# Attention's first score maxima taken between the matmuls of the value product, one spare bank per head

## The chip, the cores and the metric

One core of one Trainium2 chip runs the whole program. The metric is device time in microseconds, the median of several executions. One further execution was recorded by the profiler; all rows below are from that one. Engines in the rows: PE is TensorE's matmul, PEld its weight load, DVE is VectorE, ACT is ScalarE, POOL is GpSimd.

## The reference

Four blocks follow one another on 1250 rows of 768 numbers: two graph convolutions, a transformer block, a graph attention block and a mixture of experts. The change lies in the transformer block:

```python
xa = _ln(x, ln1_g, ln1_b)
q = (xa @ wq.T + bq).reshape(B, N, HEADS, HD).transpose(0, 2, 1, 3)
k = (xa @ wk.T + bk).reshape(B, N, HEADS, HD).transpose(0, 2, 1, 3)
v = (xa @ wv.T + bv).reshape(B, N, HEADS, HD).transpose(0, 2, 1, 3)
s = jax.nn.softmax(jnp.einsum('bhqd,bhkd->bhqk', q, k) / np.float32(np.sqrt(HD)), axis=-1)
o = jnp.einsum('bhqk,bhkd->bhqd', s, v).transpose(0, 2, 1, 3).reshape(B, N, DIM)
```

There are 12 heads of 64 numbers. The softmax needs the largest score of each row before it can exponentiate.

## The kernel before, in words

Each engine has its own program, written out by hand, and semaphores order them; nothing is scheduled automatically. The 1250 tokens are 10 tiles of 125 (`TT`, `TL`); 12 heads are 6 pairs of heads, one head on partitions 0 to 63, the other on 64 to 127.

The stage in question has three parts. First come the projections to queries and keys (the `qk` jobs, L581), which ScalarE moves out of PSUM.

Second comes the **value product**, `half_rows` (L649): for each of 10 token tiles two halves of 384 columns, each half 6 matmuls over the 768 inputs with all 128 rows of the array, 20 halves in all. The halves go round six PSUM banks (`job_banks`). VectorE adds the bias to each half as it writes it to SBUF (`value_half`, L1642), and after each second half updates one tile of the residual (`bias_masked`, L1648). The two `outer` weight pieces of the product lie in `ystage` and `hstage`.

Third come the **first scores**: for the first pair of heads, before attention's main loop can start, the scores of all 1250 queries against all keys are computed in 30 steps (10 token tiles by 3 groups of 417 keys, `query_scores`, L888), and VectorE takes the maximum of each row (`maximum`, L1659). A step is two matmuls, one per head, with 64 rows of the array each, and two maxima. The scores go to three pairs of `job_banks` in turn (`turn_bank`). After steps 11 and 20 VectorE splits the maxima of four and of three token tiles into three bf16 parts (`split_peaks`, L1667 to L1673); after steps 14 and 23 TensorE turns these into rows (`turn_peaks`, L897) and VectorE copies them to `peak_rows` (L1684). The third group is split and turned in the main loop.

Then the main loop begins with `key_scores` (L922, L926). In it the scores of the next pair (L888 again), key scores and the mixing of the values (`mix_values`, L939, 125 rows of the array and 64 columns per head) alternate.

Two more names: `free_turn` is TensorE's wait until the maximum that last read a bank is done. `bias_out` (on ScalarE) moves the row of the output bias and the masks out of the two `unit_bank`s and raises `bias_rows` to 3. A matmul in f32 shows as two records on PE in the rows, so a half of the product is 12 records.

Of the kernel before, what the change touches and what calls it, by code (L numbers as in the profile page):

```python
# [18 lines left out]
BF16 = mybir.dt.bfloat16  # L19
# [8 lines left out]
N = 1250  # L28
# [203 lines left out]
def build(nc, A, out):  # L232
    ctx = ExitStack()
    with ctx:
# [334 lines left out]
        def _(pe):  # L569
# [70 lines left out]

            def half_rows(kts, f, weights, name, loads):

                for t in range(TT):
                    for c in range(2):
                        bank = tile_bank()
                        if t == 0 and c == 0:
                            pe.wait_ge(S[f"{name}_in"], 16 * loads)
                        for k in range(kts):
                            mm = nc.tensor.matmul(bank[0:TL, 0:D // 2], f[:, k, tok(t)], weights(k, c * (D // 2)), start=(k == 0),  # L649
                                                  stop=(k == kts - 1))  # L650
                        mm.then_inc(S["tile_done"], 1)
                pe.wait_ge(S["tile_used"], tiles[0])

# [174 lines left out]
            if BLOCKS > 1:  # L828
# [38 lines left out]
                mm.then_inc(S["bias_turned"], 1)  # L867
                E.wait_all_out()
                half_rows(KD, f0, outer_w, "wqkv", 2 * KD)

                def turn_bank(u, ahead):

                    return (4, 0, 2)[u % 3] if ahead else 4

                def free_turn(u, h, ahead):

                    if u - 1 - 2 * ahead >= 0:
                        pe.wait_ge(S["turn_used"], 2 * (u - 1 - 2 * ahead) + h + 1)  # L880

                def query_scores(hp, i, u, ahead=False):

                    t, c = divmod(i, 3)
                    for h in range(2):
                        mine = slice(h * HD, h * HD + HD)
                        free_turn(u, h, ahead)
                        nc.tensor.matmul(banks[0:TL, turn_bank(u, ahead) + h, 0:CW], f1[mine, hp, tok(t)],  # L888
                                         rk[mine, hp, EVEN[c]:EVEN[c] + CW], start=True, stop=True).then_inc(S["turn_done"], 1)

                def turn_peaks(b, u, ahead=False):

                    g, n = PEAKS[b]
                    free_turn(u, 1, ahead)
                    pe.wait_ge(S["peak_split"], len(peak_turns) + 1)
                    for j in range(n):
                        mm = nc.tensor.matmul(banks[:, turn_bank(u, ahead), j * TL:(j + 1) * TL], parts[:, j, :], ident_b,  # L897
                                              start=True, stop=True)
                    mm.then_inc(S["turn_done"], 2)
                    peak_turns.append(u)  # L900

                def sum_masses(q, u):

                    free_turn(u, 1, False)
# [37 lines left out]

                pe.wait_ge(S["bias_rows"], 3)
                u, peak_turns = 0, []
                for i in range(STEPS):
                    query_scores(0, i, u, True)
                    u += 1
                    if i in (14, 23):
                        turn_peaks(i // 9 - 1, u, True)
                        u += 1  # L950
                pe.wait_ge(S["turn_used"], 2 * u)
# [395 lines left out]
        def _(dve):  # L1347
# [226 lines left out]
            if BLOCKS > 1:  # L1574
# [61 lines left out]

                dve.wait_ge(S["x_saved"], 16)
                dve.wait_ge(S["bias_rows"], 2)

                def value_half(t, c, bank, at):  # L1640

                    return V.tensor_tensor(xt[:, t, at], bank, v_row[:, at], ALU.add)  # L1642

                def bias_masked(t):

                    if t == 0:
                        dve.wait_ge(S["bias_rows"], 3)
                    V.scalar_tensor_tensor(t0[:, t, :], o_row, keep[:, 0, t:t + 1], t0[:, t, :], ALU.mult, ALU.add)  # L1648

                take_halves(value_half, bias_masked)  # L1650

                turn = [0]

                def maximum(i, bank=4):

                    t, c = divmod(i, 3)
                    for h in range(2):
                        dve.wait_ge(S["turn_done"], 2 * turn[0] + h + 1)
                        V.tensor_reduce(peaks[:, t, h, c:c + 1], banks[0:TL, bank + h, 0:CW], AX.X, ALU.max).then_inc(S["turn_used"], 1)  # L1659
                    turn[0] += 1  # L1660
# [17 lines left out]

                def peaks_turned(b, hp, bank=4):
# [4 lines left out]
                    V.tensor_copy(peak_rows[hp % 2][:, g * TL:(g + n) * TL], banks[:, bank, 0:n * TL]).then_inc(S["turn_used"], 2)  # L1684

# [17 lines left out]

                V.memset(zs[:, 0:1], 0.0)
# [4 lines left out]
                for t in E.TO:  # L1709
                    t.wait(dve)  # L1710
                for i in range(STEPS):
                    maximum(i, (4, 0, 2)[turn[0] % 3])
                    if i in (11, 20):
                        for k in range(5):
                            split_peaks(i // 9 - 1, k)
                    if i in (14, 23):
                        peaks_turned(i // 9 - 1, 0, (4, 0, 2)[turn[0] % 3])
                for first in range(0, HP * STEPS, GROUP):
# [413 lines left out]
```

## Time and profile before

| what | us |
|---|---|
| median of 3 runs | 3012.85 (3010.19 to 3015.22) |
| the profiled execution's own time | 3016.29 |
| its span, first to last instruction | 3014.6 |
| PE busy in the span | 2671.1 (89%) |
| DVE busy in the span | 1079.1 (36%) |

The profiled execution lies 3.4 us above the median, so a difference worked out from its rows is applied to the median. Busy shares are means over all stages; the stage of the change is about 114 us of the 3014.6.

### The profile page before, as it was taken

The page shows a single profiled execution, that of the slowest core. Times are in us where ns is not written, and L with a number is a line of the kernel's source. Part 1 is how long each engine was busy: PE and PEld are TensorE (multiplying, and loading weights), DVE is VectorE, ACT ScalarE, POOL GpSimd, SP SyncE. Part 2 cuts the span into 40 slices and gives each one's busy share as a digit, 9 for nine tenths or more (in the row PEclk, how much of TensorE's full clock was granted, in tenths as well). Part 3 has the DMA queues.
Part 4 walks back from the last instruction along what each step waited for, and adds up shares of the span by engine and source line. Part 5 has one row for each costly group of instructions (what it writes and reads, how often), then busy time and mean ns, then how long its engine had stood idle before and what let it go on. Part 6 is the DMA issues. An engine that isn't in the chain of part 4 may idle for free.

```text
span 3014.6 us, 35708 instructions
## 1 busy us (share of the span) xinstructions
PE 2671.1 (89%) x13396; PEld 1653.9 (55%) x13397; DVE 1079.1 (36%) x2213; ACT 526.6 (17%) x900; POOL 383.6 (13%) x290
## 2 busy tenths in 40 slices
PE   5778998999999999998999999999997799999970
PEld 5565745555544444445555655545554577777750
DVE  7788032000276655623232283137113300000006
ACT  0211103111013333321110131013002011111111
POOL 0000000000036666650000000000000000000012
PEclk7998999999999999999999799999998899999995
DMA  2001102200000001030011100000005420133234
GB/s 74 1 1 33 31 11 65 63 32 21 1 1 1 1 1 32 1 78 0 16 52 74 42 16 16 0 5 26 0 22 192 158 115 31 37 125 137 87 123 145
DMA packets 43535, 140.73 MB, mean 47 GB/s; under 512 B 8040, under 2 KB 28003, under 8 KB 40575
## 3 DMA queue, kind: packets, MB, share of 16 engines
q1 hardware_dynamic: 31984, 88.68, 8.2%
q0 software_dynamic: 11456, 50.77, 5.7%
q8 instruction: 62, 1.02, 0.1%
q14 instruction: 33, 0.27, 0.0%
HBM read 115.32 MB, written 25.66 MB: 47 GB/s over the span
## 4 chain that ended last, share of the span: by engine, by line
PE 74%; DVE 12%; issue 7%; DVEq 3%; ACT 2%; POOL 1%; DMA 1%; ACTq 0%; POOLq 0%; SPq 0%
PE job_banks L581 25%; PE job_banks L649 9%; PE job_banks L1078 9%; PE job_banks L1089 8%; PE job_banks L888 4%; PE job_banks L922 4%; PE unit_bank L939 4%; PE job_banks L813 1%; DVE R L1659 1%; DVE hstage L1515 1%; PE job_banks L624 1%; PE job_banks L758 1%; PE job_banks L926 1%; DVE hstage L1811 1%; DVE hstage L1809 1%
## 5 line engine op out<-in xcount | busy, mean ns | idle before, releaser
L581 PE MATMUL job_banks<-F,weights 128*128 128x417 f32 (+1 forms) x1488 | 535.1, 521 | 13.5 <-DVE F L1590 5.0
L581 PEld LDWEIGHTS job_banks<-F,weights 128*128 128x128 f32 x1488 | 284.9, 193 | 254.7 <-issue 254.6
L581 PE MATMUL job_banks<-R,hstage 125*128 125x417 f32 (+1 forms) x720 | 255.0, 515 | 3.9 <-DVE hstage L1789 3.9
L1659 DVE TENSOR_REDUCE R<-job_banks 125x1 f32<-125x417 f32 x360 | 194.0, 586 | 146.3 <-PE job_banks L888 145.7
L758 PE MATMUL job_banks<-hstage 125*128 125x100 bf16 x2160 | 151.6, 231 | 62.2 <-DVE hstage L1515 56.9
L581 PEld LDWEIGHTS job_banks<-R,hstage 125*128 125x128 f32 x720 | 136.3, 190 | 119.9 <-issue 119.9
L888 PE MATMUL job_banks<-R,F 64*125 64x417 f32 x720 | 168.2, 543 | 23.3 <-DVE R L1692 11.0
L758 PEld LDWEIGHTS job_banks<-hstage 125*128 125x128 bf16 x2160 | 122.7, 111 | 87.1 <-DVE hstage L1515 86.7
L1078 PE MATMUL job_banks<-kstage,R 128*128 128x128 f32 x1344 | 157.2, 280 | 8.8 <-issue 7.7
L1078 PEld LDWEIGHTS job_banks<-kstage,R 128*128 128x128 f32 x1344 | 156.4, 197 | 13.7 <-issue 9.5
L922 PE MATMUL job_banks<-F,R 64*125 64x417 f32 x720 | 157.6, 514 | 1.4 <-DVE R L1659 1.4
L1089 PE MATMUL job_banks<-R,weights 128*128 128x384 f32 x448 | 148.2, 489 | 10.4 <-ACT weights L1115 10.4
L1115 ACT ACTIVATE F<-job_banks 125x250 f32<-125x250 f32 (+3 forms) x142 | 79.5, 568 | 373.2 <-PE job_banks L763 207.1
L1513 DVE TENSOR_SCALAR hstage<-iota,F 125x1250 bf16<-125x1250 f16 x216 | 118.1, 547 | 52.6 <-PE job_banks L758 30.4
L1268 ACT ACTIVATE ystage<-job_banks 125x834 f32<-125x834 f32 x90 | 77.9, 866 | 263.1 <-PE job_banks L926 262.6
L649 PE MATMUL job_banks<-hstage,F 128*125 128x384 f32 x360 | 122.9, 486 | 0.7 <-issue 0.7
L1089 PEld LDWEIGHTS job_banks<-R,weights 128*128 128x128 f32 x448 | 84.0, 190 | 69.4 <-ACT weights L1115 13.7
L1078 PE MATMUL job_banks<-kstage,F 128*128 128x128 f32 x960 | 112.5, 280 | 7.8 <-issue 7.8
L1952 DVE COPY kstage<-job_banks 128x512 f32<-128x512 f32 x25 | 17.3, 692 | 284.8 <-PE job_banks L1060 284.8
L888 PEld LDWEIGHTS job_banks<-R,F 64*125 64x125 f32 x720 | 67.8, 185 | 93.0 <-DVE R L1659 42.1
L1078 PEld LDWEIGHTS job_banks<-kstage,F 128*128 128x128 f32 x960 | 111.7, 197 | 11.8 <-issue 10.2
L1089 PE MATMUL job_banks<-F,weights 128*128 128x384 f32 x320 | 105.9, 489 | 7.4 <-ACT weights L1115 7.4
(346 smaller groups left out, 3136.5 us busy)
## 6 DMA issues: line engine op xcount, KB each, us to landing
R<-in_down SPq DMA_DIRECT2D x4, 3072.0 KB, 11.2
R<-in_up SPq DMA_DIRECT2D x4, 3072.0 KB, 18.6
F<-in_down SPq DMA_DIRECT2D x4, 3072.0 KB, 10.9
F<-in_up SPq DMA_DIRECT2D x4, 3072.0 KB, 17.7
y_dram<-ystage POOLq DMA_DIRECT2D x24, 384.0 KB, 2.6
weights<-in_wqkv SPq DMA_DIRECT2D x12, 384.0 KB, 2.9
weights<-in_gat_w SPq DMA_DIRECT2D x12, 384.0 KB, 3.0
R<-in_gat_wt POOLq DMA_DIRECT2D x1, 4608.0 KB, 15.8
```

The costliest lines, as they stand in the source:

```text
L581: mm = nc.tensor.matmul(jp[s][0:m, c, 0:n], lhs(s, k), rhs(k, at, n), start=(k == 0), stop=(k == kts - 1))
L649: mm = nc.tensor.matmul(bank[0:TL, 0:D // 2], f[:, k, tok(t)], weights(k, c * (D // 2)), start=(k == 0), stop=(k == kts - 1))
L758: mm = nc.tensor.matmul(sets[b % 2][:, k, 0:4 * PER], hot_src[s][:, k * TL:k * TL + P], hot_dst[s].rearrange("p q d -> p (q d)"), start=Fa ...
L888: nc.tensor.matmul(banks[0:TL, turn_bank(u, ahead) + h, 0:CW], f1[mine, hp, tok(t)], rk[mine, hp, EVEN[c]:EVEN[c] + CW], start=True, stop= ...
L922: nc.tensor.matmul(banks[0:TL, 2 * (n % 2) + h, 0:CW], rk[mine, hp, tok(kt)], f1[mine, hp, qs_], start=True, stop=False)
L939: mm = nc.tensor.matmul(up[q % 2][h * HD:(h + 1) * HD, 0:CW], xt[:, kt, hp * P + h * HD:hp * P + (h + 1) * HD], p_tile[n % HELD][:, h, :], ...
L1078: mm = nc.tensor.matmul(jp[0][:, j // 4, j % 4 * P:(j % 4 + 1) * P], w_down[h][:, bass.ts(j * KD + k, P)], x_feat[:, bass.ts(k, P)], start ...
L1089: mm = nc.tensor.matmul(jp[1][:, c, 0:D // 2], z_feat[:, bass.ts(k, P)], w_up[h][:, bass.ds(k * D + c * (D // 2), D // 2)], start=(k == 0) ...
L1115: return nc.scalar.activation(o, i, func, **kw)
L1268: nc.scalar.activation(p_tile[n % HELD], banks[0:TL, 2 * (n % 2):2 * (n % 2) + 2, 0:CW], ACT.Exp, scale=HD ** -0.5).then_inc(S["exp_done"], 1)
L1513: V.tensor_scalar(hot_src[s][:, 0:N], iota[0:TL, :], srcf[:, bass.ds(e, 1)], None, ALU.is_equal)
L1659: V.tensor_reduce(peaks[:, t, h, c:c + 1], banks[0:TL, bank + h, 0:CW], AX.X, ALU.max).then_inc(S["turn_used"], 1)
```

## The change

The 30 steps of the first scores no longer follow the value product but stand inside it. `half_rows` takes a function `step`, called after the third of the six matmuls in each of the first 10 halves, and after the last matmul of each of the 20 halves, 30 calls in all. VectorE's `take_halves` calls its own `step` (the maxima) at the same places. Since the product goes round all six `job_banks`, the scores go to the two `unit_bank`s instead, one for each head; a head's next scores wait for the maximum of its previous ones. TensorE now waits for `bias_rows` 3 ahead of the product, where it waited behind it, because ScalarE reads the `unit_bank`s until then. `peak_rows` moves from the ends of `ystage` and `hstage`, which hold the product's weights, to the two weight slots. VectorE's four preparations (`parts`, `minus_b`, `ones_64`, `ident_b`) move ahead of the product.

```diff
-        p_tile += [w[0:TL, 0:pw].rearrange("p (h n) -> p h n", h=2) for w in wsl]
-        peak_rows = [f[:, 2 * pw:2 * pw + N // 2].bitcast(BF16) for f in (Y, H)]
+        peak_rows = [w[:, 0:N // 2].bitcast(BF16) for w in wsl]
...
-            def half_rows(kts, f, weights, name, loads):
+            def half_rows(kts, f, weights, name, loads, step=None):
...
                         for k in range(kts):
                             mm = nc.tensor.matmul(bank[0:TL, 0:D // 2], f[:, k, tok(t)], weights(k, c * (D // 2)), start=(k == 0),
                                                   stop=(k == kts - 1))
+                            if step is not None and k == 2 and 2 * t + c < TT:
+                                step()
                         mm.then_inc(S["tile_done"], 1)
+                        if step is not None:
+                            step()
...
-                    return (4, 0, 2)[u % 3] if ahead else 4
+                    return up[h] if ahead else banks[:, 4 + h, :]
...
-                    if u - 1 - 2 * ahead >= 0:
-                        pe.wait_ge(S["turn_used"], 2 * (u - 1 - 2 * ahead) + h + 1)
+                    if u >= 1:
+                        pe.wait_ge(S["turn_used"], 2 * (u - 1) + h + 1)
...
+                def first_scores():
+                    i, u = turns_out
+                    query_scores(0, i, u, True)
+                    if i in (14, 23):
+                        turn_peaks(i // 9 - 1, u + 1, True)
+                    turns_out[:] = [i + 1, u + 1 + (i in (14, 23))]
...
+                E.wait_all_out()
+                pe.wait_ge(S["bias_rows"], 3)
+                half_rows(KD, f0, outer_w, "wqkv", 2 * KD, first_scores)
...
-                pe.wait_ge(S["bias_rows"], 3)
-                u, peak_turns = 0, []
-                for i in range(STEPS):
-                    query_scores(0, i, u, True)
...
-                def take_halves(write, finish):
+                def take_halves(write, finish, step=None):
...
+                            if step is not None and 2 * t + c < TT:
+                                step()
                             dve.wait_ge(S["tile_done"], u + 1)
                             write(t, c, banks[0:TL, u % RING, 0:D // 2], slice(c * (D // 2), (c + 1) * (D // 2))).then_inc(
                                 S["tile_used"], 1)
+                            if step is not None:
+                                step()
```

What stands on TensorE before, from the last half of the product (L649, 128 rows) to the first key scores (L922); L888 are the scores and L897 the turned maxima:

```order
L649 MATMUL job_banks<-hstage,F 125x384 x3
L888 MATMUL job_banks<-R,F 125x417 x30
L897 MATMUL job_banks<-R 128x125 x4
L888 MATMUL job_banks<-R,F 125x417 x18
L897 MATMUL job_banks<-R 128x125 x3
L888 MATMUL job_banks<-R,F 125x417 x12
L922 MATMUL job_banks<-F,R 125x417 x2
```

And in the changed kernel, first at steps 13 to 15 (halves 7 and 8), where L648 is the product:

```order
L888 MATMUL unit_bank<-R,F 125x417 x2
L648 MATMUL job_banks<-ystage,F 125x384 x3
L888 MATMUL unit_bank<-R,F 125x417 x2
L897 MATMUL unit_bank<-R 128x125 x4
L648 MATMUL job_banks<-hstage,F 125x384 x3
L888 MATMUL unit_bank<-R,F 125x417 x2
```

then at the end of the product, where L936 are the key scores:

```order
L648 MATMUL job_banks<-ystage,F 125x384 x3
L648 MATMUL job_banks<-hstage,F 125x384 x3
L888 MATMUL unit_bank<-R,F 125x417 x2
L936 MATMUL job_banks<-F,R 125x417 x2
L940 MATMUL job_banks<-weights,R 125x417 x2
```

The 60 score matmuls stood in three runs behind the product; now each pair stands alone between three or six matmuls of it, and one pair is left behind the last half.

On VectorE before, from the last value halves (L1642) and residual tile (L1648) over the preparations (L1705 to L1708) to the maxima (L1659):

```order
L1642 TENSOR_TENSOR X<-job_banks,kstage 125x384 x2
L1648 SCALAR_TENSOR_TENSOR TC<-R,small,TC 125x768
L1704 MEMSET small 128x1
L1705 MEMSET R 125x256
L1706 MEMSET R 128x125
L1707 MEMSET R 125x64
L1708 CAST R<-ident 125x125
L1659 TENSOR_REDUCE R<-job_banks 125x1 x24
L1667 TENSOR_REDUCE R<-R 125x8
```

and in the changed kernel at the start of the product, where L1660 are the maxima, L1729 the value halves and L1733 the residual tile:

```order
L1710 CAST R<-ident 125x125
L1660 TENSOR_REDUCE R<-unit_bank 125x1 x2
L1729 TENSOR_TENSOR X<-job_banks,kstage 125x384
L1660 TENSOR_REDUCE R<-unit_bank 125x1 x4
L1729 TENSOR_TENSOR X<-job_banks,kstage 125x384
L1660 TENSOR_REDUCE R<-unit_bank 125x1 x2
L1733 SCALAR_TENSOR_TENSOR TC<-R,small,TC 125x768
L1660 TENSOR_REDUCE R<-unit_bank 125x1 x2
```

The maxima stand between the value halves, two per step, and the preparations are ahead of all of them.

## Rows read from the trace of the kernel before

**Rows 1.** Chain that ended last, around the stage: start us, us, what

```profile
751.26 77.61 PE job_banks L649 x240
...
831.12 12.07 DVE R L1659 x24
...
844.47 1.48 DVE R L1659 x4
...
847.43 0.59 DVE ystage L1684
...
861.46 3.59 DVE R L1659 x7
...
865.10 0.97 PE job_banks L922 x4
```

**Rows 2.** Busy time by stretch: product, first scores, a piece of these

```profile
core 0: us, PE busy (x) PEld busy (x) DVE busy (x) ACT busy (x) POOL busy (x), PEclk, DMA share, GB/s
751.19:828.86 77.67, 77.67 (x242) 44.97 (x240) 19.75 (x28) 2.23 (x4) 0.00 (x0) 1.00 0.00 1
828.86:865.09 36.23, 31.39 (x127) 18.36 (x127) 35.38 (x81) 0.00 (x0) 0.00 (x0) 0.95 0.00 0
858.30:861.70 3.40, 3.40 (x12) 2.87 (x12) 3.12 (x7) 0.00 (x0) 0.00 (x0) 0.50 0.00 0
```

**Rows 3.** Timeline at the product's start: start us, us, engine, line, operation

```profile
751.19 2.20 PE L649 MATMUL job_banks<-ystage,F 128*125 128x384 f32 x6
751.30 0.87 ACT L1115 ACTIVATE R<-unit_bank 125x512 f32<-125x512 f32 x2 [1.78 <-PE unit_bank L865]
752.05 0.20 ACT L1115 ACTIVATE small<-unit_bank 125x20 f32<-125x20 f32 x1
```

**Rows 4.** Timeline inside the product, PE and DVE

```profile
755.16 2.10 PE L649 MATMUL job_banks<-ystage,F 128*125 128x384 f32 x6
755.46 0.56 DVE L1642 TENSOR_TENSOR X<-job_banks,kstage 125x384 f32<-125x384 f32 x1 [157.93 <-PE job_banks L649]
757.10 2.10 PE L649 MATMUL job_banks<-hstage,F 128*125 128x384 f32 x6
759.03 2.10 PE L649 MATMUL job_banks<-ystage,F 128*125 128x384 f32 x6
759.83 1.02 DVE L1648 SCALAR_TENSOR_TENSOR TC<-R,small,TC 125x768 f32<-125x768 f32 x1
```

**Rows 5.** Timeline from the product's last matmul to the first scores

```profile
828.37 0.49 PE L649 MATMUL job_banks<-hstage,F 128*125 128x384 f32 x1
828.89 0.56 DVE L1642 TENSOR_TENSOR X<-job_banks,kstage 125x384 f32<-125x384 f32 x1 [3.31 <-PE job_banks L649]
829.51 0.62 PE L888 MATMUL job_banks<-R,F 64*125 64x417 f32 x2 [0.65 <-DVE X L1642]
```

**Rows 6.** Timeline of the main loop: pairs of 64 rows beside 125 rows

```profile
874.31 0.87 PE L888 MATMUL job_banks<-R,F 64*125 64x417 f32 x4
875.10 1.62 PE L939 MATMUL unit_bank<-hstage,X 125*64 125x417 f32 x8
876.66 0.97 PE L888 MATMUL job_banks<-R,F 64*125 64x417 f32 x4
877.46 0.87 PE L922 MATMUL job_banks<-F,R 64*125 64x417 f32 x4
877.72 1.09 DVE L1659 TENSOR_REDUCE R<-job_banks 125x1 f32<-125x417 f32 x2 [1.17 <-PE job_banks L888]
```

**Rows 7.** Timeline of the first convolution: 25 rows (L806) between 128 rows (L800)

```profile
304.87 1.34 PE L800 MATMUL job_banks<-weights,F 128*125 128x256 f32 x5
...
307.13 0.59 PE L800 MATMUL job_banks<-weights,F 128*125 128x256 f32 x2
307.66 0.69 PE L806 MATMUL job_banks<-kstage,TC 25*125 25x256 f32 x2
308.28 0.48 PE L800 MATMUL job_banks<-weights,F 128*125 128x256 f32 x1
```

**Rows 8.** Timeline of the first turned maxima

```profile
845.50 0.39 PE L897 MATMUL job_banks<-R 125*128 125x125 bf16 x4 [1.30 <-DVE R L1659]
```

More of the change, by code:

```diff
@@ L867, in _, with turn_bank, free_turn @@
                 mm.then_inc(S["bias_turned"], 1)
[L868 to L880 removed]
+                turns_out, peak_turns = [0, 0], []
+                def turn_bank(h, ahead):
+                    return up[h] if ahead else banks[:, 4 + h, :]
+                def free_turn(u, h):
+                    if u >= 1:
+                        pe.wait_ge(S["turn_used"], 2 * (u - 1) + h + 1)
                 def query_scores(hp, i, u, ahead=False):
@@ L886, in query_scores @@
                         mine = slice(h * HD, h * HD + HD)
-                        free_turn(u, h, ahead)
-                        nc.tensor.matmul(banks[0:TL, turn_bank(u, ahead) + h, 0:CW], f1[mine, hp, tok(t)],
+                        free_turn(u, h)
+                        nc.tensor.matmul(turn_bank(h, ahead)[0:TL, 0:CW], f1[mine, hp, tok(t)],
                                          rk[mine, hp, EVEN[c]:EVEN[c] + CW], start=True, stop=True).then_inc(S["turn_done"], 1)
@@ L893, in turn_peaks @@
                     g, n = PEAKS[b]
-                    free_turn(u, 1, ahead)
+                    free_turn(u, 1)
                     pe.wait_ge(S["peak_split"], len(peak_turns) + 1)
                     for j in range(n):
-                        mm = nc.tensor.matmul(banks[:, turn_bank(u, ahead), j * TL:(j + 1) * TL], parts[:, j, :], ident_b,
+                        mm = nc.tensor.matmul(turn_bank(0, ahead)[:, j * TL:(j + 1) * TL], parts[:, j, :], ident_b,
                                               start=True, stop=True)
@@ L941, in mix_values @@
                     mm.then_inc(S["mix_done"], 1)
-                pe.wait_ge(S["bias_rows"], 3)
-                u, peak_turns = 0, []
-                for i in range(STEPS):
-                    query_scores(0, i, u, True)
[L947 to L950, printed above, removed]
+                u = turns_out[1]
+                assert turns_out[0] == STEPS
                 pe.wait_ge(S["turn_used"], 2 * u)
@@ L1635, in tile_stats, with turned_bank, maximum @@
                     return stats_of_tile, last
[L1637 to L1650, printed above, removed]
                 turn = [0]
-                def maximum(i, bank=4):
+                def turned_bank(h, ahead):
+                    return up[h] if ahead else banks[:, 4 + h, :]
+                def maximum(i, ahead=False):
                     t, c = divmod(i, 3)
@@ L1658, in maximum @@
                         dve.wait_ge(S["turn_done"], 2 * turn[0] + h + 1)
-                        V.tensor_reduce(peaks[:, t, h, c:c + 1], banks[0:TL, bank + h, 0:CW], AX.X, ALU.max).then_inc(S["turn_used"], 1)
+                        V.tensor_reduce(peaks[:, t, h, c:c + 1], turned_bank(h, ahead)[0:TL, 0:CW], AX.X, ALU.max).then_inc(S["turn_used"], 1)
                     turn[0] += 1
@@ L1677, in split_peaks, with peaks_turned @@
                             i.then_inc(S["peak_split"], 1)
-                def peaks_turned(b, hp, bank=4):
+                def peaks_turned(b, hp, ahead=False):
                     g, n = PEAKS[b]
@@ L1683, in peaks_turned @@
                     dve.wait_ge(S["turn_done"], 2 * turn[0])
-                    V.tensor_copy(peak_rows[hp % 2][:, g * TL:(g + n) * TL], banks[:, bank, 0:n * TL]).then_inc(S["turn_used"], 2)
+                    V.tensor_copy(peak_rows[hp % 2][:, g * TL:(g + n) * TL], turned_bank(0, ahead)[:, 0:n * TL]).then_inc(S["turn_used"], 2)
                 def masses_summed(q):
@@ L1702, in invert @@
                             S["mixed"], 1)
-                V.memset(zs[:, 0:1], 0.0)
+                for t in E.JD:
+                    t.wait(dve)
                 V.memset(parts, 0.0)
@@ L1708, in _, with first_maximum @@
                 then(V.tensor_copy(ident_b, ident[0:TL, 0:TL]))
[L1709 to L1712, printed above, removed]
+                seen = [0]
+                def first_maximum():
+                    i = seen[0]
+                    seen[0] += 1
+                    maximum(i, True)
                     if i in (11, 20):
@@ L1716, in _, with value_half, bias_masked @@
                     if i in (14, 23):
-                        peaks_turned(i // 9 - 1, 0, (4, 0, 2)[turn[0] % 3])
+                        peaks_turned(i // 9 - 1, 0, True)
+                dve.wait_ge(S["x_saved"], 16)
+                dve.wait_ge(S["bias_rows"], 3)
+                def value_half(t, c, bank, at):
+                    return V.tensor_tensor(xt[:, t, at], bank, v_row[:, at], ALU.add)
+                def bias_masked(t):
+                    V.scalar_tensor_tensor(t0[:, t, :], o_row, keep[:, 0, t:t + 1], t0[:, t, :], ALU.mult, ALU.add)
+                take_halves(value_half, bias_masked, first_maximum)
                 for first in range(0, HP * STEPS, GROUP):
```

2 lines of the change are left out of this document (1 added, 1 removed).

## The prediction

> **What bounds it now.** I read the chain that ended last first. Around the stage it is TensorE for the 77.61 us of the value product, then almost only VectorE until the first key scores at 865.10 [rows 1]. The busy times by stretch say the same: in the product PE is busy for all of its 77.67 us and DVE for 19.75; in the first scores DVE is busy for 35.38 of 36.23 us and PE for 31.39, and a busy PE there is partly one that drags on beside waits [rows 2]. So two engines take turns at being the bound. Laid over each other the two parts need 19.75 + 35.38 = 55 us of DVE in a stretch in which TensorE needs over 100: DVE no longer sets the end, and the question is what a pair of score matmuls costs TensorE once nothing hides it.
>
> The zero of the sum is the old stretch from the end of the product's last matmul to the first key score. A product record costs (757.10 - 755.16) / 6 = 0.3225 us, a half 12 of them, 3.87 us [rows 4]. The last starts at 828.37, so TensorE could have gone on at 828.69 [rows 5]; it reached the key scores at 865.10. **Removed: 36.4 us.** Everything below is added to TensorE's path, which is now the only one.
>
> **The start: +1.1.** TensorE's wait for the bias rows now lies ahead of the product. The product began at 751.19; ScalarE starts moving the rows at 751.30, because they are made by the matmuls just ahead of the product, and ends at 752.05 + 0.20 = 752.25 [rows 3]. A semaphore takes about 0.05 us from one engine to the next (861.46 + 3.59 = 865.05, key scores at 865.10) [rows 1]. Nothing else stands on PE ahead of the wait, so it is paid whole: 752.30 against 751.19.
>
> **A pair of scores alone: 0.70.** Both heads use 64 rows of the array each and run side by side: the first two are two records that begin at 829.51 together [rows 5], and in the main loop four records (two heads, two records each) begin at 0.35 intervals, a pair in 0.70: from 876.66 the next pair came after 0.80, of which 0.10 is a first weight load that nothing hid, as the pair's record of 0.97 beside the usual 0.87 shows [rows 6].
>
> **The change of rows, twice per pair: +0.39.** The pair now stands between matmuls that use all 128 rows. No row has 64 rows directly beside 128 rows and 128 columns, but two places come near. In the first convolution one matmul of 25 rows stands after every 12 records of 128 rows. A record there costs (1.34 - 0.48) / 4 = 0.215, as the first of a tile is 0.48 long and each later one ends that much after it; 14 would make 3.01. The tile from 304.87 to 308.28 took 3.41 [rows 7]: 0.40 more, for one change there and back, and no other engine is waited for in it. It splits into a gap before the first record (307.13 + 2 by 0.215 = 307.56, start 307.66) and a first record that is 0.1 longer (0.48 beside 0.59 - 0.215 = 0.375), in both directions. In the main loop, 64 rows give way to 125 rows and 64 columns: the pair from 874.31 is through at 875.01, the next starts at 875.10; its eight records, four by 0.35, would be through at 876.50, and the scores start at 876.66 and lose another 0.10 [rows 6]. There and back that is 0.35, and less only because the narrow weights load faster. So the bounds are 0 (if the weights of either kind could be loaded ahead), 0.35 and 0.40; I take 0.39.
>
> The Trainium skill ("TensorEngine Tiling (Array Packing)", Key Properties) states that a change of tiling mode, and not of the tile alone, drains TensorE, while tiles of one mode load and multiply independently. By that rule 64 rows pay like 25 do, and the sum is the +1.8 below; if only the shape of those two places were at fault it would be -9. The trace's two places agree with the rule.
>
> So a pair costs 1.09 and 30 of them 32.7, nearly what the old stage took with DVE as its bound. **29 pairs inside: +31.6.**
>
> **The last pair: +2.3.** It stands behind the last half: 0.09 for the gap, then its maxima. From the first score record to the first maximum 1.06 (876.66 to 877.72), two maxima 1.09 [rows 6], 0.05 to TensorE. The value half (0.56) runs ahead of the maxima while the scores are made, and the residual tile behind them, where before it also lay beside scores.
>
> **Two turns of the maxima: +3.2.** `turn_peaks` waits for the maxima of the pair just issued. After step 14 the pair begins at S; its maxima end at S + 2.15, the turn begins at S + 2.20 and its four matmuls take 0.39 [rows 8], of which some 0.17 is the last one's way out, as a product record of 0.49 outlasts its pace of 0.32 [rows 4, 5], so 0.22 holds up TensorE. The product goes on at about S + 2.5, where it would have gone on at S + 0.89. In the old stage this wait cost little, as DVE had the maxima of other banks to take; now it is 1.6 each. The copy behind it (0.59) [rows 1] hides behind the next three product matmuls, 1.93 us.
>
> **Costed at nothing.** A bank per head in place of three: the next pair comes 3 us later (1.09 + 1.93), the bank is free 2.2 after the pair began, so 0.8 us spare. DVE's longest detour is after step 11: splitting (1.28, from 843.19 to 844.47) [rows 1] and a residual tile (1.02) [rows 4]. Step 12's maxima then end at S + 5.7 instead of 5.2; step 13 comes at S + 6.0. The preparations move to where DVE waited 157.93 us for the product [rows 4]; without that cover they would cost 0.6. `peak_rows` in the weight slots: SP's next load into these waits for the last mix of attention in both kernels, so no DMA moves. ScalarE and POOL have nothing in this stretch [rows 2].
>
> **Clock.** The old stage had one stretch of 3.40 us at half the granted clock, 1.2 GHz, after TensorE had worked in short pieces; in the product it was full [rows 2]. The new stage keeps TensorE at work throughout, so I expect no such stretch. Its worth is inside the 36.4 already.
>
> **Sum:** 1.1 + 31.6 + 2.3 + 3.2 - 36.4 = **+1.8 us** on the profiled execution's 3016.29. That one lies 3.4 above the median, so the median should go from 3012.85 to 3014.6, no change that can be measured: 0.2% (6 us) is about what runs of this kernel can tell.
>
> **Rivals.**
> *A, the change of rows is free.* Then a pair is 0.70: 29 by 0.70 = 20.3, the last 2.2, the turns 1.75 each; 1.1 + 20.3 + 2.2 + 3.5 - 36.4 = -9.3, 3003.5 us. For it: within one mode the loads do hide, a pair follows a pair at 0.70 [rows 6]. Against it: both places where rows change show the gap, and neither waits for another engine. If half of it went (one direction), -4, still within 0.2%.
> *B, the heads go one after the other.* If the second head's matmuls wait for the first's, each pair costs 0.70 more: +21 in all, 3035 us. For it: in the old stage the pairs mostly ran so, since each head waited for its own maximum, 0.50 apart (12.07 / 24) [rows 1]. Against it: where both banks were free, at 829.51 and 876.66, they ran together [rows 5, 6]. It decides for slower once a pair costs over 1.23.
> *C, the single bank stalls TensorE.* If DVE is later than I have it, 19 pairs that come 3 us after the one before wait for it. It takes a delay of 0.8 + 0.25 us on each to reach 6 us; at 0.5 us of wait each, +11, 3024 us. Against it: DVE has some 3.3 us of work per half of 6 us there.
>
> **Chances.** My forecast (-2 to +5) 0.75, A with its halfway forms 0.14, B 0.05, C 0.06. Only full A goes below -6, so faster by over 0.2%: 0.12; B and C give slower 0.11; within 0.2%: 0.77. The likeliest case's own range is 3010 to 3018. For 8 in 10 I let it reach halfway into A and the small end of C: 3007 to 3019.
>
> **What the next profile would show.** Right: pairs of L888 in which both heads start within 0.01 us, about 1.09 from the last product record's due end to the next one's normal pace; two gaps of some 1.4 us at the turns; the product's first matmul 1.1 us later against the bias matmuls; stage of about 116 us against 113.9; DVE about half idle in it. Wrong: product records that follow scores without a gap (A), score records of two heads 0.35 or more apart (B), idle time of PE before L888 put down to the maxima (C).

## The result and the profile after

| what | before | after |
|---|---|---|
| median of 20 runs each, us | 3013.3 (3009.55 to 3015.59) | 3018.8 (3012.05 to 3025.46) |
| the profiled execution's own time | 3016.29 | 3015.93 |
| its span | 3014.6 | 3013.9 |
| PE busy | 2671.1 | 2667.9 |
| DVE busy | 1079.1 | 1080.5 |

The change makes the kernel slower: the ratio of after to before is 1.0021, 95% interval 1.0014 to 1.0028, and the medians differ by 5.5 us. The forecast was +1.8 and no change that can be measured, so it was wrong. That 3018.8 still lies in its range, 3007 to 3019, is luck: the upper end was meant for rival C, which did not appear. The two profiled executions don't show this by their spans, as one happened to lie above its median and the other below. What can be compared are pieces of them that run the same code. I measure the stage from the first of the 20 matmuls that turn the masks (L865 before, L868 after; they stand just ahead of the product) to the first key score: 115.14 us before, 118.43 after. So **the stage itself costs 3.3 us**, where the prediction had 1.8.

The busy times by stretch, after: the new stage from its first product matmul to its last pair, and its first 3 us (answering to [rows 2]).

```profile
core 0: us, PE busy (x) PEld busy (x) DVE busy (x) ACT busy (x) POOL busy (x), PEclk, DMA share, GB/s
746.30:859.95 113.65, 111.29 (x365) 52.28 (x365) 53.80 (x100) 0.94 (x1) 0.00 (x0) 0.99 0.00 1
746.30:749.30 3.00, 3.00 (x5) 1.77 (x6) 0.00 (x0) 0.94 (x1) 0.00 (x0) 0.50 0.00 0
```

VectorE is now busy for less than half of the stage, as the prediction's first part had it, and TensorE for nearly all. The second row is what it did not have: the product's first 3 us ran at a granted clock of 0.50, which is 1.2 GHz.

The chain of waits of after, at the start, at the two turns, between them and at the end (start us, us, what; answering to [rows 1, 3, 5, 8]):

```profile
743.71 1.26 PE unit_bank L868 x20
...
744.99 0.87 ACT R L1123 x2
...
745.95 0.35 issue
746.30 3.66 PE job_banks L648 x6
749.96 0.90 PE unit_bank L888 x4
750.86 2.13 PE job_banks L648 x6
752.99 0.90 PE unit_bank L888 x4
...
792.36 0.95 PE unit_bank L888 x4
793.31 1.08 DVE R L1660 x2
...
794.44 0.39 PE unit_bank L897 x4
794.83 1.99 PE job_banks L648 x6
796.82 0.90 PE unit_bank L888 x4
...
813.90 0.90 PE unit_bank L888 x4
...
818.87 0.90 PE unit_bank L888 x4
...
828.79 0.95 PE unit_bank L888 x4
...
835.13 0.90 PE unit_bank L888 x4
...
859.95 0.90 PE unit_bank L888 x4
860.85 1.22 issue
862.07 0.97 PE job_banks L936 x4
```

Three things are read from it. From pair to pair it is 752.99 - 749.96 = 3.03 us, and six product records are 6 by 0.3225 = 1.935 [rows 4], so a pair costs 1.095. The first six records took 3.66 where later ones take 2.13. At the turn the next pair comes 796.82 - 792.36 = 4.46 after the one before it, 1.43 later than the usual 3.03.

The timeline of after shows how a pair stands among the product's matmuls (the answer to [rows 4]):

```profile
749.89 0.97 PE L888 MATMUL unit_bank<-R,F 64*125 64x417 f32 x4
750.79 2.20 PE L648 MATMUL job_banks<-hstage,F 128*125 128x384 f32 x6
...
753.82 0.29 PEld L648 LDWEIGHTS job_banks<-ystage,F 128*125 128x125 f32 x2 [0.60 <-DVE X L1729]
753.82 0.59 PE L648 MATMUL job_banks<-ystage,F 128*125 128x384 f32 x1
```

Four records of two heads fit into 0.97 us, as in the main loop: the heads run side by side. The product's first record behind them is 0.59 long where one usually is 0.49: its weight load begins together with it, hidden by nothing.

### The profile page after: what moved, and what is told of

Same layout as the page of the kernel before. It is cut to its first block, busy times and chain, and to the rows that moved or that the text cites. A ratio compares the mean times of both kernels' runs of the same rounds, so it can differ in the third digit from the quotient of the medians.

```text
span 3013.9 us, 35705 instructions
## 1 busy us (share of the span) xinstructions
PE 2667.9 (89%) x13396; PEld 1639.2 (54%) x13397; DVE 1080.5 (36%) x2212; ACT 526.4 (17%) x900; POOL 384.5 (13%) x290
## 4 chain that ended last, share of the span: by engine, by line
PE 75%; DVE 11%; issue 7%; DVEq 3%; ACT 2%; POOL 1%; DMA 1%; ACTq 0%; POOLq 0%; SPq 0%
PE job_banks L580 26%; PE job_banks L648 9%; PE job_banks L1086 9%; PE job_banks L1097 8%; PE job_banks L936 4%; PE unit_bank L953 4%; PE job_banks L888 4%; PE job_banks L816 1%; DVE hstage L1523 1%; PE job_banks L623 1%; PE job_banks L940 1%; PE job_banks L761 1%; DVE hstage L1828 1%; DVE hstage L1830 1%; PE job_banks L803 1%
## 5 line engine op out<-in xcount | busy, mean ns | idle before, releaser
L1660 DVE TENSOR_REDUCE R<-job_banks 125x1 f32<-125x417 f32 x300 | 163.6, 587 | 145.1 <-PE job_banks L888 144.6
L936 PE MATMUL job_banks<-F,R 64*125 64x417 f32 x720 | 157.6, 514 | 1.2 <-issue 1.2
L888 PE MATMUL job_banks<-R,F 64*125 64x417 f32 x600 | 137.7, 535 | 22.4 <-DVE weights L1685 11.3
L648 PE MATMUL job_banks<-hstage,F 128*125 128x384 f32 x360 | 123.8, 489 | 0.7 <-issue 0.7
L1988 DVE COPY ystage<-job_banks 128x384 f32<-128x384 f32 x48 | 26.8, 557 | 234.1 <-PE job_banks L1097 234.1
```

The costliest lines, as they stand in the source:

```text
L888: nc.tensor.matmul(turn_bank(h, ahead)[0:TL, 0:CW], f1[mine, hp, tok(t)], rk[mine, hp, EVEN[c]:EVEN[c] + CW], start=True, stop=True).then_ ...
L936: nc.tensor.matmul(banks[0:TL, 2 * (n % 2) + h, 0:CW], rk[mine, hp, tok(kt)], f1[mine, hp, qs_], start=True, stop=False)
L1660: V.tensor_reduce(peaks[:, t, h, c:c + 1], turned_bank(h, ahead)[0:TL, 0:CW], AX.X, ALU.max).then_inc(S["turn_used"], 1)
```

## The experiments

In all tables below the stage is that from the masks' matmuls to the first key score, from one trace of each kernel; the times are medians of 8 to 20 executions (four in e12) beside runs of the kernel before on the same chip. The theory after the result was that the prediction's prices of pairs and turns hold, and that the early wait for the bias rows costs more than its 1.1 us, because TensorE comes out of it at half clock. The main rival was that the pairs inside the product cost something more that the stage does not show, in what follows.

### The wait put back behind the product's first matmuls (e1)

```diff
-                pe.wait_ge(S["bias_rows"], 3)
                 half_rows(KD, f0, outer_w, "wqkv", 2 * KD, first_scores)
...
                 def first_scores():
                     i, u = turns_out
+                    if i == 0:
+                        pe.wait_ge(S["bias_rows"], 3)
```

Only the first scores need the `unit_bank`s, so the wait can stand three product matmuls later.

> The changed kernel with one wait moved: TensorE waits for the bias rows ahead of the first scores (after three matmuls of the product), not ahead of the product. Its profile lost about 3 us in the stage against before, of which 1.5 were a stretch at half clock at the product's start, and its median is 5.5 to 6.3 us above before. Theory 1 (the early wait costs its 1.1 us and lets the clock fall at the product's start): 2.6 to 5 us less than the changed kernel, so 1 to 3 us above before (ratio 1.0003 to 1.0010), no half clock at the start, less spread. Rival 2 (the excess lies in the mixed stage itself or behind it): only the 1.1 us go, 5 us above before (1.0017).

Stage 115.55, 2.9 less than after, no stretch at half clock; time 3018.52, ratio to before 1.0016 [1.0007, 1.0025]. The chain at the start:

```profile
743.80 1.24 PE unit_bank L868 x20
745.04 2.13 PE job_banks L648 x6
747.17 0.90 PE unit_bank L888 x4
```

In the stage the theory holds: the first six records take 2.13 instead of 3.66, and the wait is gone. But the median did not follow. It lies 5.6 us above before, as rival 2 had it. That is the first sign of something behind the stage.

### The early wait alone in the kernel before (e2), and with TensorE kept at work in it (e10)

```diff
+                pe.wait_ge(S["bias_rows"], 3)
                 half_rows(KD, f0, outer_w, "wqkv", 2 * KD)
...
-                pe.wait_ge(S["bias_rows"], 3)
                 u, peak_turns = 0, []
```

> The kernel before with this one wait put ahead of the product and nothing else. Theory 1: 1.1 us plus the half clock at the start, 2.6 to 5 us slower than before (1.0009 to 1.0016), and a half-clock stretch in the first 10 us of the product. Rival 2: 1.1 us (1.0004), full clock.

Stage 117.76, 2.62 more than before, time 3015.21, ratio 1.0005 [0.9996, 1.0014], +2.3. The chain at the product's start, and the stretch at half clock:

```profile
748.00 1.26 PE unit_bank L865 x20
...
749.28 0.88 ACT R L1115 x2
...
750.24 0.35 issue
750.59 17.64 PE job_banks L649 x49
```

```profile
750.40:753.80 3.40, 3.21 (x5) 1.82 (x6) 0.00 (x0) 1.13 (x1) 0.00 (x0) 0.50 0.00 0
```

So the wait does it by itself, with no score inside the product. The trace shows it; the median, uncertain by 2.7 us, can't tell the theory's 2.6 from the rival's 1.1. In e10 two matmuls whose result nobody reads stand ahead of the same wait:

```diff
+                for _ in range(2):
+                    nc.tensor.matmul(banks[0:TL, 5, 0:CW], f0[:, 0, tok(0)], f0[:, 1, 0:CW], start=True, stop=True)
+                pe.wait_ge(S["bias_rows"], 3)
                 half_rows(KD, f0, outer_w, "wqkv", 2 * KD)
...
-                pe.wait_ge(S["bias_rows"], 3)
                 u, peak_turns = 0, []
```

> The kernel before with the early wait for the bias rows ahead of the product, and two matmuls of 128 rows (0.70 us each, their result unused) put into that wait, so that TensorE works while it would have stood still. Theory 1 (the half clock at the product's start comes of TensorE standing still in the wait): no stretch at half clock at the product's start, and from the masks' matmul to the first key score 115.14 + 1.4 to 1.5 = 116.6 us. Rival (the half clock comes at this place whatever TensorE does in the wait): a stretch of 3.4 us at half clock as in the three kernels with an early wait, and 117.7 us or more.

The chain of e10 at the product's start, and the busy times and clock around it (L870 are the two added matmuls):

```profile
745.38 1.24 PE unit_bank L865 x20
746.62 1.59 PE job_banks L870 x4
748.22 20.00 PE job_banks L649 x62
```

```profile
745.00:752.00 7.00, 7.00 (x41) 4.60 (x40) 0.00 (x0) 2.23 (x4) 0.00 (x0) 1.00 0.00 1
```

Stage 116.78, +1.64, time 3014.17, ratio 1.0006 [0.9997, 1.0014]. The product starts 1.6 us later, as in e2 it did by 1.4, but at full clock. Theory 1 is met: the clock falls because TensorE stands still there. All four traces with an early and empty wait (after, its repeat e7, e2, e3) have the stretch of 3.4 us at the product's start, with a granted clock of 0.50 or 0.51; none of the others has it there. Neither half of this was enough alone. The same one-row matmuls with the product right behind them leave the clock full (before [rows 2], e1). So does an idle time almost as long behind the product's own matmuls and a pair: at after's first turn TensorE is idle for 1.18 us, and the granted clock of the 3.5 us behind it is 1.00. The Trainium skill ("TensorE: Matmul & The Clock Gate", Part 1) states that a gate sets TensorE's clock by how busy it has been of late; the trace agrees, with an idle time of 1.35 us behind 1.3 us of one-row matmuls.

### The turns at places of their own (e3), and both repairs (e5)

The turns move from the pair whose maxima they need to places without a pair: after the third matmul of the eleventh and the thirteenth half. VectorE's program calls them at the same places. The diff shows the table of places; `step` now gets its number.

```diff
+FIRST = {}
+for _i in range(STEPS):
+    FIRST.setdefault(_i if _i < 2 * TT else 2 * _i - 2 * TT + 1, []).append(("scores", _i))
+FIRST[2 * TT] = [("peaks", 0)]
+FIRST[2 * TT + 4] = [("peaks", 1)]
...
-                    if i in (14, 23):
-                        turn_peaks(i // 9 - 1, u + 1, True)
+                    for what, i in FIRST.get(place, ()):
...
+                            turn_peaks(i, turns_out[1], True)
```

> The changed kernel with the two turns of the maxima moved to empty places (after the third matmul of halves 10 and 12), where their maxima are long done. By the sum of the prediction 3.2 us less 0.5: about 2.7 us faster than the changed kernel, 3 to 4 us above before (1.0010 to 1.0013). If the two pauses also let the clock fall in many executions, 5 us or more are won and the spread of the changed kernel shrinks (1.0003 or less).

> The changed kernel with the wait for the bias rows moved behind three matmuls of the product and the turns in empty places. By the traces of the first and third experiment its stretch from the masks to the key scores should take 113.2 us, 1.9 less than before (115.1). Theory 3 (the stage is all of it): ratio 0.9994. Theory 4 (kernels with 30 changes of rows lose some 3 us more outside of what their traces show in the stage, as the changed kernel, the first and the third experiment did): 1.1 us above before, 1.0004.

e3: stage 116.09, 2.34 less than after; time 3016.78, ratio 1.0016 [1.0007, 1.0024]. So of the turns' 2.8 us, 2.3 were the wait for the maxima just taken. e5, with e1's edit too: stage 113.24, 1.9 less than before; time 3015.17, ratio 1.0007 [0.9998, 1.0016]. The stage follows the prices; the time is again above it, by 4 us.

### Fewer trips: two pairs at a visit (e4, e13) and three (e9, e14)

A visit is the time that TensorE spends on pairs between two pieces of the product, and a trip is the way to 64 rows and back. If a trip to 64 rows and back costs 0.39 and a pair 0.70, pairs should share trips. e4 puts two pairs behind each of the first 15 halves: the product's ring gives up two `job_banks`, so that there are two sets of score banks. e9 puts three pairs into ten visits, with a ring of two banks and three sets. Both have e5's late wait and turns of their own.

```diff
+FIRST = {2 * _h + 1: [("scores", 2 * _h), ("scores", 2 * _h + 1)] for _h in range(STEPS // 2)}
+FIRST[14] = [("peaks", 0)]
+FIRST[24] = [("peaks", 1)]
...
+                ring = 4 if 4 * TT <= u < 6 * TT else RING
...
-                    return up[h] if ahead else banks[:, 4 + h, :]
+                    return up[h] if ahead and u % 2 else banks[:, 4 + h, :]
```

> Two pairs of scores side by side in each of the first 15 halves, in two sets of banks (the product then goes round four), so 15 changes of rows and back, not 30; the turns in empty places; the wait for the bias rows ahead of the first scores. By the prediction's prices 15 by 0.39 + 30 by 0.70 + 0.5 + 1.1 at the end = 28.5 against 36.4 us: 7.9 us faster than before (ratio 0.9974). Rival 2 (an excess of 4 to 5 us in the mixed stage): 3.5 us faster (0.9988). If the change of rows costs nothing, as rival A had it, it is no better than the first and third experiment together (1.000).

> The changed kernel with three pairs of first scores at a visit and ten visits in place of thirty, the wait for the bias rows just ahead of the first visit, the two turns at visits of their own. Theory 1 (a trip to the 64-row pairs and back costs 0.39, a pair 0.70): inside the product 10 x 0.39 + 30 x 0.70 = 24.9, the two turns 0.5, the end 1.1, against the 36.4 taken out: the stage from the masks' matmul to the first key score goes from 115.1 to about 105.2 us, some 10 less than before; with the 2 to 4 us that the other kernels of this kind show beyond their stage the ratio to the kernel before is 0.9975, without them 0.9967. Rival (the cost goes with the pairs and not with the trips): 30 x 1.09 as in the changed kernel, a stage near 112, ratio 1.000 or above. A ring of two product banks while the scores are made could hold TensorE back for VectorE: then the stage is longer than 107 with waits on VectorE in its chain.

The chain inside the product, e4 and then e9:

```profile
752.19 4.06 PE job_banks L652 x12
756.26 0.90 PE job_banks L893 x4
757.15 0.70 PE unit_bank L893 x4
757.86 4.07 PE job_banks L652 x12
```

```profile
747.09 7.93 PE job_banks L652 x24
755.02 0.90 PE unit_bank L893 x4
755.92 1.40 PE job_banks L893 x8
757.33 7.94 PE job_banks L652 x24
...
785.74 0.95 PE unit_bank L893 x4
786.68 3.08 DVE R L1669 x6
...
797.43 1.60 PE job_banks L893 x8
```

A visit of two pairs costs 757.86 - 752.19 - 12 by 0.3225 = 1.80, one of three 757.33 - 747.09 - 24 by 0.3225 = 2.50. With 1.095 for one these lie on a line, 0.39 + 0.70 per pair: **the trip is paid once, whatever the number of pairs**. The rival that each pair costs 1.09 falls, for one to three pairs. The Trainium skill's rule ("TensorEngine Tiling (Array Packing)", Key Properties), that a change of mode drains TensorE and tiles of one mode run independently, agrees with it.

e4 has a stage of 106.98, 8.2 less than before; time 3006.65, ratio 0.9977 [0.9968, 0.9987]. It beats both kernels. e9's stage, 108.32, missed its 105.2. At the first turn the next visit comes 797.43 - 785.74 = 11.69 us after the one before it, instead of 757.33 + 7.94 - 755.02 = 10.25, and it is much the same at the second: the turn waits for six maxima and the splitting behind them. In that time TensorE still has two pairs and six records to run, so it stands idle for only 1.0 us at each turn. The two turns cost 2.8 where 0.5 was expected. The last visit stands behind the last half besides, so TensorE waits for its maxima. Its time was that of before: 3012.34, ratio 0.9997 [0.9987, 1.0007], 6 us more than its stage says. Both were therefore measured again, side by side on one chip.

> The same kernel as in the run with two pairs at a visit, once more, beside runs of the kernel before on this chip. If what the medians show beyond the stage belongs to the kernel, the ratio is again 0.997 to 0.999, the stage 107 us; if it belongs to the chip or the hour, the ratio goes with that of the kernel with three pairs at a visit, run beside it.

> The same kernel as in the run with three pairs at a visit, once more. If the 5 us that its median shows beyond its stage (6.8 us shorter than before, the time the same) belong to the kernel, the ratio is again 0.9987 to 1.0007 and above that of the kernel with two pairs at a visit; if they belong to the chip or the hour, it comes to 0.998.

Two pairs: 3009.51, 0.9984 [0.9975, 0.9994], stage 106.98 again. Three: 3011.44, 0.9993 [0.9984, 1.0002], stage 108.32 again. Two pairs at a visit is faster than before in both measurements, by 3.4 to 6.3 us; three is not shown to be. Neither comes to what its stage gains, so the excess belongs to the kernels more than to a chip or an hour.

### What else differs: other kernels, for the excess behind the stage

`peak_rows` in the weight slots alone (e6), the kernel after (e7) and the kernel before (e8) once more, two more pairs ahead of the first key scores (e11), and the kernel before with 30 more pairs inside its product whose scores nobody reads, at the places of after (e12):

```diff
-        p_tile += [w[0:TL, 0:pw].rearrange("p (h n) -> p h n", h=2) for w in wsl]
-        peak_rows = [f[:, 2 * pw:2 * pw + N // 2].bitcast(BF16) for f in (Y, H)]
+        peak_rows = [w[:, 0:N // 2].bitcast(BF16) for w in wsl]
```

```diff
+                for h in (0, 1, 0, 1):
+                    mine = slice(h * HD, h * HD + HD)
+                    nc.tensor.matmul(banks[0:TL, 4 + h, 0:CW], f1[mine, 0, tok(0)], rk[mine, 0, 0:CW], start=True, stop=True)
                 key_scores(0)
```

```diff
...
+                def more_scores():
+                    i = more[0]
+                    if i == 0:
+                        pe.wait_ge(S["bias_rows"], 3)
+                    for h in range(2):
+                        mine = slice(h * HD, h * HD + HD)
+                        nc.tensor.matmul(up[h][0:TL, 0:CW], f1[mine, 0, tok(i // 3)], rk[mine, 0, EVEN[i % 3]:EVEN[i % 3] + CW],
+                                         start=True, stop=True)
+                    more[0] += 1
...
+                half_rows(KD, f0, outer_w, "wqkv", 2 * KD, more_scores)
```

> The kernel before with the rows of the maxima in the weight slots and nothing else. Theory 3: no difference (0.9995 to 1.0005). If the moved rows are behind the 3 us more, 1.0010.

> The changed kernel itself for a second trace: theory 3: the stretch from the masks to the key scores again 118.4 us, with a half-clock stretch at its start. Theory 4: there are executions with further half-clock stretches in the stage or more of them behind it; then this one shows up to 3 us more in one of the two places.

> The kernel before itself for a second trace: stretch from the masks to the key scores 115.1 us within 0.3; what lies ahead of the queries and behind the key scores shows by how much these move between executions of one program (some 3 us each by the six traces so far).

> The kernel before with two more pairs of 64-row score matmuls (their result unused) just ahead of the first key scores: 4 matmuls, two pairs side by side, 2 x 0.70 = 1.4 us by the rows of the old stretch. Theory 1 (the medians follow what the stage gains or loses): stage + 1.4, time + 1.4 us, ratio 1.0005. Rival (a shift of all that follows by a microsecond or two is itself worth some us, through where the stretches at half clock fall): time + 3.5 us or more, ratio 1.0012 or more, with the stage at + 1.4.

> The kernel before, whole, with 30 pairs of score matmuls added inside the product of the values at the places where the changed kernel has them (into the unit banks, nobody reads them), the wait for the bias rows ahead of the first; the old stretch of first scores stays where it was. By the prices of the changed kernel's trace the stage grows by 30 x 1.09 = 32.8 us, to 148. Theory 1 (the microseconds that the medians show beyond the stage come of something else than the pairs inside the product, as the other instructions or the old stretch that is gone): time + 32.8 within 1.5, 3045.5 at a median of 3012.7 before. Rival (64-row pairs among the product's matmuls cost something later too): time + 35 to 37 us.

All medians with their stage (e8 was one execution, 3013.38, stage 115.16):

| kernel | ratio to before | time, us | stage, us | time less stage |
|---|---|---|---|---|
| e2 early wait alone | 1.0005 [0.9996, 1.0014] | +2.3 | +2.6 | -0.3 |
| e6 peak_rows | 0.9997 [0.9988, 1.0006] | +0.2 | +0.3 | -0.1 |
| e10 filled wait | 1.0006 [0.9997, 1.0014] | +1.6 | +1.6 | 0.0 |
| e11 two more pairs | 1.0007 [0.9998, 1.0015] | +2.7 | +1.5 | +1.2 |
| e12 30 more pairs | 1.0106 [1.0090, 1.0121] | +32.0 | +32.0 | 0.0 |
| after | 1.0021 [1.0014, 1.0028] | +5.5 | +3.3 | +2.2 |
| e7 after again | 1.0016 [1.0006, 1.0026] | +5.4 | +3.4 | +2.0 |
| e1 late wait | 1.0016 [1.0007, 1.0025] | +5.6 | +0.4 | +5.2 |
| e3 turns apart | 1.0016 [1.0007, 1.0024] | +3.8 | +0.9 | +2.9 |
| e5 both | 1.0007 [0.9998, 1.0016] | +2.2 | -1.9 | +4.1 |
| e4 two pairs | 0.9977 [0.9968, 0.9987] | -6.3 | -8.2 | +1.9 |
| e13 again | 0.9984 [0.9975, 0.9994] | -3.4 | -8.2 | +4.8 |
| e9 three pairs | 0.9997 [0.9987, 1.0007] | -0.2 | -6.8 | +6.6 |
| e14 again | 0.9993 [0.9984, 1.0002] | -1.4 | -6.8 | +5.4 |

The upper five keep the old stretch of first scores and follow their stage, +0.2 us on average. The lower nine have the first scores moved into the product and lie above their stage each time, 3.9 on average. A single one of these excesses is uncertain by 2 to 3 us, as the intervals are (e12's, from four executions, by 4.7); nine of one sign, from six kernels, are unlikely to be chance. e12 speaks against the rival: 30 pairs inside the product cost what the stage shows, 32.0, and its trace has nothing more behind the stage (2148.3 us, against 2149.7 on average for its kind, below). (They cost 31.96 rather than the expected 32.8, which is 29 by 1.095 and 0.2: the last pair falls into a time in which TensorE waited for VectorE anyway [rows 5].) e11 speaks against a mere shift of what follows, though its +1.2 is within its uncertainty of the rival's 2.1, and e6 shows nothing from the move of `peak_rows`.

The traces say where the excess lies. From the first key score to the end the seven traces of the upper kind (with before and e8) take 2149.7 us on average, the nine of the lower kind 2152.6: +2.9 with a standard error of 1.1. Ahead of the stage they don't differ (746.9 and 746.3, standard errors 0.8), nor from the end of the main loop to some 1709 us (-0.2, standard error 0.5). Behind that, two places differ in the same code. At 1716 us TensorE takes up ScalarE's results three times; the first of them in the chain of before and then of after:

```profile
1715.58 0.81 ACT F L1115
1716.38 0.10 issue
1716.48 0.87 PE job_banks L624 x6
```

```profile
1715.68 0.81 ACT F L1123
1716.49 0.30 issue
1716.79 0.88 PE job_banks L623 x6
```

All nine of the lower kind have 0.20 to 0.32 three times, six of the seven others 0.02 to 0.14 (e2 has 0.25 to 0.30): some 0.5 us. At 2255 us VectorE starts 0.38 later, its wait for TensorE's result over, in all nine and in none of the seven (before, then after):

```profile
2256.03 0.04 issue
2256.07 1.30 DVE X L1424 x2
```

```profile
2253.45 0.42 issue
2253.87 1.30 DVE X L1432 x2
```

From the end of the main loop up to and with this place the nine take 932.2 us and the seven 929.7, +2.5 with a standard error of 0.6; from there to the end 759.3 and 758.7, a difference within its standard error of 0.8. The two places account for some 0.9 of the 2.5. The other 1.6 lies between 1720 and 2255 us and was not put down to single instructions. The main loop adds 0.1 (e2 apart, which has a stretch at half clock there) and the time outside the span 0.2 (1.8 to 2.0 against 1.7).

The clock does not separate the two kinds. In these 930 us the nine have 69.8 us at half clock and the seven 68.8. Over all executions, the span times the share of the clock that was not granted is on average 1.5 us more than in the runs of before beside them for the lower kind (without after, beside which no clock of before is on record), and 1.3 us more for the upper, each with a standard error of 0.9.

One rival is left that no run separates. The nine also share what the change did to VectorE's program: the maxima inside the product, the preparations ahead of it, and one instruction fewer (2212 on their pages of the profile, 2213 on those of the seven), as the MEMSET of `small` (L1704 before) is left out. e12, which has the pairs inside TensorE's product but VectorE's program of before, shows neither place. So it is not shown whether VectorE's program or the missing old stretch brings the excess, nor why either should change how fast engines take up each other's results 850 us and more later.

## Why the prediction was wrong, step by step

| step | predicted | measured in after |
|---|---|---|
| old stretch removed | -36.4 | -36.4 |
| the start | +1.1 | +1.42 |
| clock | 0 | +1.5 |
| 29 pairs | +31.6 | +31.8 |
| last pair | +2.3 | +2.2 |
| two turns | +3.2 | +2.8 |
| sum in the stage | +1.8 | +3.3 |
| behind the stage and outside the span | 0 | +2.2 by the medians |

**The first step that failed is "Clock": "The new stage keeps TensorE at work throughout, so I expect no such stretch."** The same text had TensorE wait 1.1 us ahead of the product, so it did not keep it at work throughout: that wait, behind tiny matmuls, took the clock to half, and the first 3 us of the product lost 3.66 - 2.13 = 1.53. e2 shows that the wait suffices, e10 that TensorE's standing still is what does it, e1 that without the wait it is gone. The old stretch's own half-clock piece [rows 2] did vanish, and had been almost free, since VectorE was the bound there: e6's old stretch has two such pieces, and its stage is only 0.3 longer.

**The start** was mis-sized too, by 0.3. ScalarE's part came out as read from [rows 3], but the hand-over to TensorE took 0.35 and not the 0.05 that I took from another place of the chain [rows 1], between other engines. With the clock the early wait costs 2.95 in after, and taking it away gave back 2.88.

**The pairs** were right, and they were the largest term: 1.095 against 1.09, with the gap and the unhidden first load in both directions. Rival A (0.70) is excluded by the 1.095, and e4 and e9 find the trip and the pair apart. Rival B is excluded by two heads in 0.97 us. Rival C did not appear: every visit but the turns follows the last at 3.03 or 4.97 us with no wait on VectorE in the chain.

**The turns** are 0.4 less, as the first ends 1.43 late (above), and at the second the pairs stand 835.13 - 828.79 = 6.34 apart instead of 818.87 - 813.90 = 4.97, 1.37 more; the product's records behind a turn are 0.14 shorter in all than behind a pair, perhaps because the turn's own matmuls already use 125 rows, which no run tested. **The last pair** is 862.07 - 859.95 + 0.09 = 2.2.

**The second step that failed is the end of the sum.** It stopped at the first key score and so put everything behind it at nothing, without a reason. Of the 3.7 us between the forecast and the medians 1.5 are in the stage; 2.2 came behind it and outside the span, where the same code runs. Where they are is shown in part; what causes them stays open. e1 is the reason not to put the slowdown down to the clock alone: with the clock's loss gone, its median was as high as after's.

**What runs can tell** was set too wide, at 0.2% or 6 us. With 20 executions of each kernel the interval reaches 0.07% to either side, so 0.21% is clear of zero.

## What to carry to other kernels

Small matmuls that use 64 rows paid 0.39 us here for each trip in among matmuls that use 128, whether one, two or three pairs went along: let pairs share trips, and let whatever needs their result come a visit later. More at a visit is not always better: three pairs had fewer trips than two and the longer stage (108.32 against 106.98), because of what waited for their maxima. Before moving a wait ahead of a long run of TensorE's work, ask what TensorE did just before it: here an empty 1.4 us cost as much again in clock, and the wait was only needed three matmuls later. And compare a trace stage by stage: spans of two executions of the same code differ by more than this change did.

## What the runs showed of the hardware that was not expected

- An idle time of 1.35 us on TensorE, behind 1.3 us of one-row matmuls, was followed by 3.4 us at half clock in four traces of four; with matmuls of 128 rows in that time the clock stayed full, and it did behind an idle time of 1.18 us inside the product.
- A hand-over from ScalarE to TensorE took 0.35 us at the product's start, and at another place 0.10 or 0.30 for the same code, nearly always by which kernel it was.
- Executions of the same code ahead of the stage took from 743.4 to 750.0 us, 6.6 us apart. By tendency it took longer with more time at half clock (the two with 99 us of it took 743.4 and 745.3, the four with 119 us 745.8 to 750.0).
